# Selective-scan layer: softplus and base steps at other places of a chunk, the third spread and last sum ahead of the transposes, the last group's h*C shared

### Which function is being tuned?

```python
xn = layer_norm(x, ln_g, ln_b)             # x is normalised once before as well
u, z = split(xn @ in_proj_w)               # two times 256
u = silu(depthwise_causal_conv(u, conv_w, conv_b))
dt, Bm, Cm = split(u @ x_proj_w)           # 8, 16, 16
delta = softplus(dt @ dt_proj_w + dt_proj_b)
A = -exp(A_log)
h[t] = exp(delta[t] * A) * h[t-1] + delta[t] * Bm[t] * u[t]
y[t] = sum_n h[t] * Cm[t] + u[t] * D
out = residual + (y * silu(z)) @ out_proj_w
```

### Which lines change?

ScalarE's softplus step is split: exp and 1+e come after tile 13, the logarithm after tile 18, and the silus after tile 18 also. The step that reads the next chunk's B, C and dt out comes at tile 4 and not 6. The base (residual) of a chunk is written in the same chunk at tile 26 and not in the next. GpSimd's four softplus steps go from groups 2, 3, 4, 5 to groups 3, 4 (two of them) and 5. On TensorE the third spread and the fourth sum of the chunk before go ahead of the transposes and of the delta projection. In the last chunk's last group GpSimd multiplies two tiles one by one and VectorE the other two; TensorE projects the base first and then sums tile by tile; VectorE has 6 of its 24 statistics ahead of the last gate and 18 behind it.

```diff
+    LAST_ON_DVE = 2
@@ GpSimd
+            def last_group(f):
+
+                for k in range(K - J, K - LAST_ON_DVE):
+                    pool.wait_ge(scan_done, K * f + k + 1)
+                    hk = h[:, k % H_RING, :]
+                    g.tensor_tensor(hk, hk, bc_rep[:, f % 2, J + k % J, :], ALU.mult).then_inc(hc_done, 1)
+
             def body(f, first, second, finish):
                 for gr in range(G):
-                    if 2 <= gr < 6 and second:
-                        softplus_step(f + 1, gr - 2)
+                    if 3 <= gr < 6 and second:
+                        for step in ((0,), (1, 2), (3,))[gr - 3]:
+                            softplus_step(f + 1, step)
                     if gr == 6 and second:
                         mul_group(f + 1)
+                    if not second and gr == G - 1:
+                        last_group(f)
+                        continue
@@ VectorE
+            for k in range(K - LAST_ON_DVE, K):
+                dve.wait_ge(scan_done, K * (CHUNKS - 1) + k + 1)
+                hk = h[:, k % H_RING, :]
+                v.tensor_tensor(hk, hk, bc_rep[:, (CHUNKS - 1) % 2, J + k % J, :], ALU.mult).then_inc(last_hc, 1)
             dve.wait_ge(x1_done, CHUNKS - 2)
-            for i in range(SCORED):
+            for i in range(SCORED // 4):
+                v.bn_stats(stats[:, i, :], x_all[:, i, :])
+            gate(CHUNKS - 1, 1)
+            for i in range(SCORED // 4, SCORED):
                 last = v.bn_stats(stats[:, i, :], x_all[:, i, :])
             last.then_inc(x1stats_done, 1)
-            gate(CHUNKS - 1, 1)
@@ ScalarE
-            def softplus_logs(n):
+            def softplus_exps(n):
                 act.wait_ge(dact_done, 2 * n + 2)
                 a.activation(e[:, :, :], ln[:, :, :], ACT.Exp, scale=-1.0).then_inc(e_ready, 1)
...
                 a.activation(delta[:, :, :], e[:, :, :], ACT.Identity, bias=1.0).then_inc(one_plus_ready, 1)
+
+            def softplus_logs(n):
                 a.preload_act_table_set("natural_log")
...
                     exp_tile(f, k)
-                    if second and k == 6:
+                    if second and k == 4:
                         bc_out(f + 1)
...
-                    if second and k == 16:
+                    if second and k == 13:
+                        softplus_exps(f + 1)
+                    if second and k == 18:
                         softplus_logs(f + 1)
-                    if finish and k == (12 if first else 6):
-                        base_out(f - 1)
+                    if k == 26:
+                        base_out(f)
                     if finish and k == 28:
                         x1_out(f - 1)
-                    if first and k == 16:
+                    if first and k == 18:
                         to_silu()
...
-                    if second and k == 16:
+                    if second and k == 18:
                         to_exp()
...
-            base_out(CHUNKS - 1)
@@ TensorE
-                    if gr + 1 < G:
+                    if gr + 1 < G and not (finish and second and gr == 1):
                         spread_w(f, gr + 1)
                     if second and gr == 0:
                         project_bc_dt(f + 1)
+                        if finish:
+                            spread_w(f, 2)
+                            sum_states(f - 1, 3)
                         if first:
                             transpose_x(f + 2)
                         project_delta(f + 1, first)
-                    if finish and gr == 1:
+                    if finish and not second and gr == 1:
                         sum_states(f - 1, 3)
...
+            def last_sum():
+
+                f = CHUNKS - 1
+                for k in range(K - 2 * J, K):
+                    if k == K - 2 * J:
+                        pe.wait_ge(hc_done, K * f + K - J)
+                    elif K - J <= k < K - LAST_ON_DVE:
+                        pe.wait_ge(hc_done, K * f + k + 1)
+                    elif k >= K - LAST_ON_DVE:
+                        pe.wait_ge(last_hc, k - K + LAST_ON_DVE + 1)
+                    q = k // J % Q
+                    last = t.matmul(y_ps[1][DG * q:DG * q + DG, :], gather[:, :], h[:, k % H_RING, :],
+                                    start=False, stop=(k % J == J - 1))
+                last.then_inc(nsum_done, 1)
+
             walk(pe, body)
-            sum_states(CHUNKS - 1, 3)
             pe.wait_ge(x1_done, CHUNKS - 1)
-            project_out(CHUNKS - 1)
+            project_base(CHUNKS - 1)
+            last_sum()
+            project_y(CHUNKS - 1)
```

More of the change, by code:

```diff
@@ L178, in mamba_layer @@
         nsum_done = sem("nsum_done")
+        last_hc = sem("last_hc")
         diag_ready = sem("diag_ready")
@@ L672, in _ @@
             softplus_parts(0)
+            softplus_exps(0)
             softplus_logs(0)
@@ L823, in sum_states, with project_base, project_y, project_out @@
                 last.then_inc(nsum_done, 1)
-            def project_out(f):
+            def project_base(f):
                 pe.wait_ge(base_ready, f + 1)
+                for b in range(CB):
+                    t.matmul(pa[1][:, P * b:P * b + P], ident[:, :], base[:, b, :], start=(b == 0), stop=False)
+            def project_y(f):
                 pe.wait_ge(yg_done, 2 * f + 2)
                 for b in range(CB):
-                    t.matmul(pa[1][:, P * b:P * b + P], ident[:, :], base[:, b, :], start=True, stop=False)
                     for half in range(HALVES):
                         last = t.matmul(pa[1][:, P * b:P * b + P], yg[:, half, P * b:P * b + P], w_out[:, half, :],
-                                        start=False, stop=(half == HALVES - 1))
+                                        start=False, stop=(b == CB - 1 and half == HALVES - 1))
                 last.then_inc(op_done, 1)
+            def project_out(f):
+                project_base(f)
+                project_y(f)
             pe.wait_ge(consts_ready, 1)
```

### Where does the old version spend its time?

The page is one execution under the profiler, slowest core; times in us unless marked ns, Lnnn a source line. Parts: engine busy times, 40 slices in busy tenths (PEclk is TensorE's granted clock), DMA queues, the critical chain, the costliest instruction groups (busy, mean ns, idle before and its releaser), DMA issues. The chain is left out here.

```text
span 672.9 us, 8887 instructions
## 1 busy us (share of the span) xinstructions
PE 485.0 (72%) x1985; PEld 234.8 (35%) x1985; DVE 557.3 (83%) x948; ACT 378.1 (56%) x660; POOL 507.5 (75%) x289
## 2 busy tenths in 40 slices
PE   0896757986885898588689757777885514888783
PEld 0342212331241233133123212323441413887773
DVE  2459999989989998998999899999997583665553
ACT  1489845962984687298377729635651102665552
POOL 5503799799979969988996997999655444777774
PEclk9997977977897797789789778987897755999998
DMA  7074514604612461360245136536302397887760
GB/s 184 4 154 101 126 44 102 127 12 92 130 34 57 97 115 23 90 139 17 66 100 103 31 87 182 96 90 160 143 0 125 132 265 266 318 292 293 269 226 17
DMA packets 47308, 82.53 MB, mean 123 GB/s; under 512 B 9453, under 2 KB 18993, under 8 KB 47024
## 3 DMA queue, kind: packets, MB, share of 16 engines
q1 hardware_dynamic: 42752, 76.51, 42.3%
q0 software_dynamic: 2496, 4.76, 2.9%
q10 hardware_dynamic: 2032, 0.95, 0.7%
HBM read 31.46 MB, written 9.45 MB: 61 GB/s over the span
## 5 line engine op out<-in xcount | busy, mean ns | idle before, releaser
L401 POOL TENSOR_TENSOR h<-h,bc_rep 128x2048 f32<-128x2048 f32 x64 | 289.8, 4528 | 12.3 <-POOL carry L393 12.3
L491 DVE TENSOR_TENSOR_SCAN h<-da,carry,dbu 128x512 f32<-128x512 f32 x228 | 279.0, 1263 | 13.8 <-ACT da L660 9.1
L821 PE MATMUL y_ps<-h,gather 128*32 128x512 f32 x512 | 152.0, 749 | 60.5 <-POOL h L401 60.5
L660 ACT ACTIVATE da<-delta_rep,a_rep 128x512 f32<-128x512 f32 x228 | 150.0, 713 | 27.8 <-DVE h L491 27.2
L476 DVE TENSOR_TENSOR dbu<-w_ps,bc_rep 128x512 f32<-128x512 f32 x228 | 145.1, 682 | 0.0
L821 PEld LDWEIGHTS y_ps<-h,gather 128*32 128x32 f32 x512 | 32.8, 134 | 178.2 <-issue 102.8
L803 PE MATMUL w_ps<-w,spread 128*128 (+1 forms) x114 | 64.3, 648 | 17.6 <-DVE dbu L476 17.0
L764 PE MATMUL pa<-xn_t,w_tap 128*128 (+1 forms) x128 | 61.0, 624 | 1.7 <-ACT xn_t L576 1.0
L1155 POOL DMA_INDIRECT rows<-x_rows,id_in x39 | 38.0, 975 | 21.5 <-issue 11.0
L1166 POOL DMA_INDIRECT out<-done_rows,id_out x39 | 39.7, 1018 | 17.3 <-issue 9.6
L1293 DVE TENSOR_SCALAR xhat<-rows 128x128 f32<-128x128 f32 x39 | 14.3, 366 | 38.2 <-DMA rows<-x_rows,id_in 38.0
(11 more groups left out here) (193 smaller groups left out, 717.6 us busy)
## 6 DMA issues: line engine op xcount, KB each, us to landing
now<-record SPq DMA_DIRECT2D x39, 579.0 KB, 3.7
bc_rep<-bc_scratch SPq DMA_DIRECT2D x32, 512.0 KB, 10.3
delta_rep<-delta SPq DMA_DIRECT2D x256, 64.0 KB, 2.0
record<-w_turned SPq DMA_DIRECT2D x2, 2048.0 KB, 11.1
x_rows<-x_ext SPq DMA_DIRECT2D x4, 532.0 KB, 8.3
x_ext<-in_L_attn_x SPq DMA_DIRECT2D x4, 512.0 KB, 9.6
xn_t<-in_L_ffn_W SPq DMA_DIRECT2D x1, 2048.0 KB, 9.6
w_turned<-xn_t SPq DMA_DIRECT2D x1, 2048.0 KB, 14.1
```

The costliest lines, as they stand in the source:

```text
L401: g.tensor_tensor(hk, hk, c_rep, ALU.mult).then_inc(hc_done, J)
L491: v.tensor_tensor_scan(h[:, k % H_RING, :], da_bank[k][:, :] if on_pool(f, k) else da[:, k % DA_RING, :], dbu_pool[:, k, :] if on_pool(f, ...
L660: a.activation(da_bank[k][:, :] if on_pool(f, k) else da[:, k % DA_RING, :], delta_rep[:, gr, :], ACT.Exp, scale=a_rep[:, gr, j:j + 1]).th ...
L821: last = t.matmul(y_ps[half][DG * q:DG * q + DG, :], gather[:, :], h[:, k % H_RING, :], start=False, stop=(j == J - 1))
```

### What were the times without the change?

| | us |
|---|---|
| median of 3 runs | 678.01 (676.51 to 678.05) |
| the profiled execution | 674.67 |
| its span in the trace | 672.9 |
| VectorE busy (DVE) | 557.3 (83%) |
| GpSimd busy (POOL) | 507.5 (75%) |
| TensorE busy (PE) | 485.0 (72%) |
| ScalarE busy (ACT) | 378.1 (56%) |
| mean granted TensorE clock | 0.859 of full |

### Did it help?

Change in run time: +1.5%.

The change makes the kernel slower: 687.71 us (687.09 to 687.89, 4 runs) against 677.59 us (676.51 to 678.05, 4 runs), ratio 1.015 with a 95% interval of 1.0132 to 1.0168. 663 us had been forecast.

A forecast was written before the change was run, and what follows sets the result against it. VectorE was taken to bound the kernel up to 512 us, busy 53.5 of 56 us in a middle window. From 678.0 us, 9 for returned waits and 6 at the end were subtracted: 663 us, range 658 to 671.

The forecast's parts named there:

- normalised x, softplus parts and exps then start later: On ScalarE in each chunk: these start later because the moved sum runs ahead of TensorE's transposes and delta projection (3.12 us).
- the exp of tile 19: Middle chunks: with the sum moved ahead, ScalarE's exponential is left with little lead over VectorE at tile 19.
- 2.4 us per chunk: VectorE's waits before the scans on ScalarE's exp and TensorE's sum, of which 1.6 us was counted as gained.
- The adverse case: Moved sum waits for GpSimd and runs at half clock (6.29 us), VectorE waits 3 us more per chunk: 690 us; slower 0.04.
- The end: After the last scan: tile-by-tile multiplication and earlier sums finish the layer near 521 us, 6 us gained.
- VectorE's statistics and aggregates: Behind VectorE's last gate: 18 of 24 statistics (3.5 us) and aggregates (1.7 us) end the layer near 521 us.
- ScalarE's stretch: After tile 16, 183.6 to 197.8 us, causing the exp wait; after splitting, about 8.5 us remain behind tile 18.
- The return of the waits on exp and on the sum: VectorE before the scans: 9.1 us on exp and 3.5 us on the sum; 9 us gained over the layer.
- third sum: TensorE's state sum behind transposes and delta projection; VectorE waits 3.5 us on it in five waits; moved ahead of them.

### Why was the prediction wrong?

**The main cause.** The change puts one state sum, the fourth of the chunk before, ahead of the transposes of the next x on TensorE. The changed kernel takes 687.7 us; with only that sum put back behind the delta projection, and all the rest of the change kept, it takes 660.6 us (ratio to the kernel before 0.9758). That one step costs 25 to 27 us: 27.1 by these medians, 25.8 when each is first compared with the kernel before on its own chip, and 25.1 in the traces (the expert layer begins at 538.42 and at 513.36 us). VectorE's waits over the scans say the same: 27.1 + 3.4 + 1.3 = 31.8 us against 6.8 us, 25.0 us of difference. With the sum alone moved forward, and a short matmul pair (the third spread) left behind the transposes, the kernel took 687.9 us.

**How it costs.** The transposes need `xh`, x normalised by ScalarE. In the kernel before it is ready at 230.12 us, and the transposes start then:

```profile
228.48 1.64 ACT L570 ACTIVATE xh<-x_ext,shift_n,scale_n 128x128 f32 x4
...
230.26 1.11 PE L756 MATMUL pa<-ident,xh 128*128 128x128 f32 x4 [3.22 <-ACT xh L570]
```

In the changed kernel `xh` is ready at 237.46 us and the transposes start at 243.59, 6.1 us later: 1.2 us until GpSimd's last product is there (238.64), and 5.0 us of the sum itself. So the wait for GpSimd is the smaller part, and the sum's own length the larger. From there the lateness runs through another engine and back: transposed x, ScalarE's normalised x, three exp tiles, the second half of delta, ScalarE's softplus parts, and only then may TensorE project u into the same banks. Counted from `xh`, the first projection of u ends after 12.3 us in the kernel before and after 18.7 in the changed one. The fourth spread, which has nothing to do with any of that, stands behind the projection. In the kernel before it was ready 2.3 us before VectorE wanted it (242.22 + 1.02 against 245.57 us); now VectorE waits 5.3 us for it per middle chunk. A chunk takes 61.56 us in place of 58.12, since 5.3 us of spread wait came and some 1.7 us of exp wait went. Over the layer the last scan ends 16.6 us later (528.86 against 512.22), and with 5.8 us gained behind it the expert layer begins 10.8 us later; the medians differ by 10.1.

**The step that failed.** The prediction followed the late transposes to ScalarE ("normalised x, softplus parts and exps then start later") and stopped there, at the exp of tile 19. That exp indeed hardly waits: 1.3 us in all where it had been 9.1. What it left out is the way back: TensorE's u projection waits for the softplus parts (3.35 us idle), and TensorE runs its instructions in order, so the spread waits as well. Of 2.4 us per chunk it counted 1.6 as gained; 3.4 were lost. The Trainium skill, "PSUM — Partial Sum Buffer", section "Engine vs sequencer instructions", states that matmuls start and complete in program order; the trace agrees, with the spread starting at 255.99 us, as the projection of 249.88 to 256.15 us ends, although its bank had been free since the multiply of 240.43 to 241.71 us had read it.

**The half clock was part of it.** The changed kernel's u projection of 8 instructions takes 6.27 us after 3.35 us of idle TensorE, and 6.25 to 6.57 us in all five middle chunks; the same 8 took 3.70 us in the kernel before, where nothing preceded them but work. Windows of TensorE with its granted clock (third value from the end), first the changed kernel, then the kernel before:

```profile
249.88:255.00 5.12, 5.12 (x6) 2.18 (x7) 1.85 (x2) 4.70 (x8) 2.93 (x2) 0.50 0.54 102
```

```profile
238.70:242.40 3.70, 3.70 (x11) 1.78 (x10) 3.34 (x4) 3.70 (x7) 3.60 (x1) 1.00 0.94 188
```

0.50 is 1.2 GHz and 1.00 is 2.4 GHz. The clock cost 2.6 us at the projection and 1.3 us at the moved sum (4.97 us against 3.63 at full clock). If each microsecond of these passes on to the spread, an estimate from these rows, up to 3.9 of the 5.3 us of each wait follow from the clock. The Trainium skill, "TensorE: Matmul & The Clock Gate", section "What's actually happening", says that activity releases the throttle and that idleness is the throttled state; these rows agree. The adverse case in the prediction had half clock for the moved sum, 3 us more per chunk and 690 us, with a chance of 0.04. Its size was nearly right: 690 is reached with six chunks, and with the five in which the wait appears the same 3 us give 687. Its place was half right: the moved sum ran partly at half clock, and the larger loss of clock came later, at the projection. A path that was worked out to within 3 us of the outcome had been given far too small a chance, because the estimate beside it had left out the return path that makes it happen.

**What was right.** The end: 6 us forecast, 5.4 us measured with that part alone in the kernel before (670.8 against 676.2 us), and 15.4 us shortened to 9.6 between the last scan and the expert layer. VectorE's statistics and aggregates, not the output, end the layer, as forecast (536.46 + 1.69 against 535.14 + 0.60 us). ScalarE's stretch: with the order on TensorE put back, the exp waits fall from 9.1 to 0.3 us.

**Half right.** The return of the waits on exp and on the sum was taken to be 9 us gained (1.6 us per chunk, which over five chunks is 8.0 and over six 9.6). With the order on TensorE put back, the kernel took 666.4 us, 9.8 less than the kernel before; less the 5.4 us of the end, that is 4.4 us for the other new places, most of all the softplus steps', because the waits on the sum grew from 4.7 to 10.3 us in their stead. The prediction was right that this sum (its "third sum", the fourth when counted from one) is the next limit, and the change aimed at it. Moving it in front was the wrong remedy; taking the third spread out from in front of it brought another 5.8 us (666.4 to 660.6 us, a difference across two chips; the waits on the sum fell by 3.5).

**Still open.** How much of the 25 to 27 us would remain if TensorE's clock stayed at full was not measured. With the sum moved and the third spread not, the projection ran at full clock (3.70 us) in three of the five middle chunks, and the kernel was as slow; but there the moved sum itself took 5.2 to 6.4 us in place of 3.63 (a granted clock of 0.50 for most of the 6.4), so the clock is not ruled out as the larger part. Nor was the wait for GpSimd's product separated from the sum's length by a run; that split is read from the trace.

### What carries over to other kernels?

When a step is moved ahead on an in-order engine, ask how long it runs, what it waits for, and who waits behind it, and follow that lateness through every engine until it either meets slack or comes back to the first one. A long step should not be put ahead of short ones that are ready and start a chain through other engines, least of all when it also waits for the slowest engine's last product, even where it is itself what the critical engine wants next; what can be moved out from in front of it is short work that is ready early. And where an experiment moves two steps at once, try each alone: here one was worth some 6 us and the other cost 21 us when moved alone.

### What was not expected of the hardware?

The order on TensorE alone, in the kernel before, cost 38 us (714.6 us), while in the changed kernel the same order cost 21 us (687.7 against 666.4, across two comparisons): the places on ScalarE and the order on TensorE do not add up, since the waits on exp rose from 9.1 to 17.8 us only with the old places.

The same 8 projection instructions took 6.25 to 6.57 us after 3.35 to 3.37 us of idle TensorE, in all five middle chunks of the changed kernel, with a granted clock of 0.50 for some 5 us. After 2.49 us of idle time it came out either way: with the sum alone moved they took 3.70 us at a granted clock of 1.00 in three chunks and over 5 us at 0.69 and 0.71 in the other two. So an idle gap in front of a batch of matmuls has no fixed price here, and one chunk's timeline can mislead.
